# A mixture-of-experts stage: every expert over every token, against sorted blocks of 256 token-expert pairs

## Time and profile before

| | before |
|---|---|
| time, median of 3 runs (lowest to highest) | 5206.05 us (5194.42 to 5213.03) |
| time of the profiled execution | 5206.18 us |
| its span | 5204.4 us |
| busy: TensorE matmul, VectorE, ScalarE, GpSimd | 4209.8, 3052.3, 2473.7, 1839.1 us |
| stretch 780 to 910 us, within the stage: busy TensorE, VectorE, ScalarE, GpSimd | 123.85, 53.55, 39.67, 38.67 of 130 us |
| granted TensorE clock in that stretch, share of full speed | 0.96 |
| granted clock in 390 to 520 us, another stage | 0.75 |
| data moved by DMA in the execution | 149.33 MB |

### The profile page before, as it was taken

How to read it: one execution, slowest core, us unless ns; L and a number is a source line. 1 busy time by engine, 2 the same in 40 slices (tenths; PEclk the granted TensorE clock), 3 DMA queues, 4 the chain that set the end, 5 groups by cost and what they waited for, 6 DMA issues and landing times. The chain is left out here.

```text
span 5204.4 us, 85209 instructions
## 1 busy us (share of the span) xinstructions
PE 4209.8 (81%) x30996; PEld 3110.5 (60%) x30996; DVE 3052.3 (59%) x5824; ACT 2473.7 (48%) x5055; POOL 1839.1 (35%) x1408
## 2 busy tenths in 40 slices
PE   7535599999772357699889988998898899889988
PEld 3212377777330133577667766776677677667766
DVE  3454344443659785676567656665675567557755
ACT  1262233322333323566556645655565566546654
POOL 0000022222000000576067606750775077507750
PEclk8677699999785578899999989999999999999989
DMA  0000011110000000211111111101111111111111
GB/s 26 18 0 7 13 49 40 40 40 1 13 17 0 16 0 8 74 39 24 42 27 39 22 42 31 37 20 42 33 37 25 36 32 36 33 30 34 34 33 57
DMA packets 52218, 149.33 MB, mean 29 GB/s; under 512 B 10739, under 2 KB 13006, under 8 KB 47566
## 3 DMA queue, kind: packets, MB, share of 16 engines
q1 hardware_dynamic: 51799, 143.89, 9.9%
HBM read 90.06 MB, written 4.27 MB: 18 GB/s over the span
## 5 line engine op out<-in xcount | busy, mean ns | idle before, releaser
L1893 PE MATMUL la_proj_ps<-layer_wa,la_xs 128*128 128x512 f32 x3456 | 953.8, 412 | 102.7 <-DVE la_xs L2105 97.3
L1893 PEld LDWEIGHTS la_proj_ps<-layer_wa,la_xs 128*128 128x128 f32 x3456 | 614.5, 191 | 219.2 <-DVE la_xs L2105 102.5
L2086 POOL TENSOR_TENSOR la_rot<-la_rot,la_rb 128x512 f32<-128x512 f32 x384 | 496.2, 1292 | 543.4 <-DVE la_rb L2125 543.4
L2089 POOL TENSOR_TENSOR la_rn<-la_norm,la_minus_half 128x8 f32<-128x8 f32 x384 | 645.6, 1681 | 0.0
L2049 ACT ACTIVATE la_pr<-la_s_ps,la_nb 128x128 f32<-128x128 f32 x1536 | 439.3, 368 | 302.4 <-DVE la_nb L2138 302.4
L2138 DVE TENSOR_REDUCE la_nb<-la_s_ps 128x4 f32<-128x512 f32 x384 | 265.7, 692 | 486.1 <-PE la_s_ps L1938 484.2
L2268 PE MATMUL lf_gu<-lf_xh,layer_wf 128*128 128x512 f32 x1152 | 407.6, 416 | 44.2 <-DVE lf_xl L2384 44.2
L2094 POOL TENSOR_TENSOR la_rot<-la_rot,la_rn 128x512 f32<-128x512 f32 x384 | 401.2, 1045 | 30.1
L642 POOL TENSOR_TENSOR moe_hgw<-moe_hg,moe_share 128x512 f32<-128x512 f32 x144 | 190.9, 1325 | 506.9 <-ACT moe_hg L611 495.5
L2006 ACT ACTIVATE la_sq<-la_proj_ps 128x512 f32<-128x512 f32 x384 | 229.6, 598 | 222.7 <-PE la_proj_ps L1893 219.1
L1987 PE MATMUL la_t_ps<-la_oT,layer_wa 128*128 128x256 f32 x2304 | 307.6, 292 | 8.5 <-DVE la_oT L2158 8.5
(11 more groups left out here) (413 smaller groups left out, 9556.4 us busy)
## 6 DMA issues: line engine op xcount, KB each, us to landing
la_vm<-la_vt SPq DMA_DIRECT2D x186, 260.0 KB, 2.9
lf_raw<-in_l_wqkv SPq DMA_DIRECT2D x72, 256.0 KB, 2.7
moe_raw<-in_moe_w SPq DMA_DIRECT2D x9, 1536.0 KB, 7.5
la_raw<-in_l_w SPq DMA_DIRECT2D x54, 256.0 KB, 2.7
moe_share<-expert_weights SPq DMA_DIRECT2D x9, 1024.0 KB, 4.7
layer_tabs<-in_rotary SPq DMA_DIRECT2D x7, 1024.0 KB, 4.8
lf_raw<-in_l_wo SPq DMA_DIRECT2D x24, 256.0 KB, 3.0
first_raw<-in_l_wqkv SPq DMA_DIRECT2D x3, 1024.0 KB, 4.9
```

The source lines that it names most:

```text
L1893: last = nc.tensor.matmul(proj_ps[:, n % 2], xs[p][:, t % 2, c, :], W.wq(q, c, first, 512), start=(c == 0 and k == 0), stop=(c == C - 1 an ...
L2086: nc.gpsimd.tensor_tensor(part, part, rb[:, j % 2], ALU.add).then_inc(sum_ok, 1)
L2089: nc.gpsimd.tensor_tensor(dst, norm2[:, t % 2, j, :], minus_half[:, :], ALU.pow).then_inc(pow_ok, 1)
```

```diff
+BT = 256
+BJ = BT // P
+NB = TOPK * T // BT + NE - 1
 def router(...):
-            sp.dma_start(w_dram, wT[0:NE + 1, :]).then_inc(stored, 16)
...
+                for n in range(NT // 2):                       # TensorE turns the tokens to rows
+                    for i in range(2):
+                        for c in range(C):
+                            last = nc.tensor.transpose(xt_ps[:, n % 2, i, c * P:(c + 1) * P],
+                                                       XN[:, c, t * P:(t + 1) * P], K.ident[:, :])
+                pe.wait_ge(marked, 1)
+                nc.tensor.matmul(tot_ps[:, :, :], K.ones[:, :], marks[:, :, :], start=True, stop=True)
+                nc.tensor.matmul(rank_ps[:, :, :], earlier, marks[:, :, :], start=True, stop=False, ...)
+                for n in range(1, NT):
+                    last = nc.tensor.matmul(rank_ps[:, n:NT, :], K.ones[:, :], marks[:, 0:NT - n, :], ...)
...
+                # VectorE: some 20 small operations on [128, 16, 8] or less, each waiting for the last
+                own(tr(count, tot_ps[:, :, :].rearrange("p t e -> p e t"), AX.X, ALU.add))
...
+                nc.vector.tensor_copy(slots[:, :, :], slot_f[:, :, :])
...
+                nc.vector.tensor_copy(owner[:, :], owner_f[:, :])
+def load_owned(sp, raw, we_dram, owner, b, loaded):
+    e = sp.value_load(owner[0:1, b:b + 1], min_val=0, max_val=NE - 1)
+    sp.dma_start(raw[:, (b + 1) % 2, :], we_dram[ds(e, 1)].rearrange("o p w -> p (o w)")).then_inc(loaded, 16)
+def shared_expert(...):          # the old steps k for one expert, without the GpSimd product
+            def _(pool):
+                pool.wait_ge(x_cleared, 16)
+                for t in range(T // P):
+                    for k in range(TOPK):
+                        nc.gpsimd.indirect_dma_start(
+                            x_dram, bass.IndirectOffsetOnAxis(ap=slots[:, k, t:t + 1], axis=0),
+                            xt[:, t, :], None).then_inc(scattered, 16)
+                pool.wait_ge(scattered, 16 * TOPK * (T // P))
...
+def expert_blocks(...):
+        N = NB * FC
+            def _(sp):
+                for b in range(NB + 4):
+                    if b < NB:
+                        if b >= 2:
+                            sp.wait_ge(turned, b - 1)
+                        sp.dma_start(xb[:, b % 2], rows_of(x_dram, b)).then_inc(x_ok[b % 2], 16)
+                    if 1 <= b < NB:
+                        if b >= 3:
+                            sp.wait_ge(wl_ok, PIECES * (b - 2))
+                        load_owned(sp, raw, we_dram, owner, b, raw_ok[b % 2])
+                    if b >= 4:
+                        n = b - 4
+                        sp.wait_ge(y_ok, n + 1)
+                        sp.dma_start(rows_of(y_dram, n), y_sb[:, n % 2]).then_inc(stored[n % 2], 16)
+            # TensorE
+                turn(0)
+                for k in range(N + 2):
+                    if k < N:
+                        up(k)           # waits for prod k-2; 12 matmuls of 256 columns
+                    if k % FC == 1 and k // FC + 1 < NB:
+                        turn(k // FC + 1)
+                    if k >= 2:
+                        down(k - 2)     # waits for low k-2; 6 matmuls of 256 columns
+            # ScalarE
+                for k in range(N + 3):
+                    b, i = divmod(k, FC)
+                    if k < N:
+                        silu(k)
+                    if 1 <= k <= N:
+                        take_high(k - 1)
+                    if b + 1 < NB:
+                        if i == 2:
+                            x_high(b + 1)
+                        else:
+                            w_high(b + 1, min(i, PIECES - 1))    # first waits for raw_ok of b+1; 1024 columns
+                    if i == 2 and b >= 1:
+                        take_y(b - 1)
+            # VectorE: product(k), take_low(k - 1), then x_low or w_low, in the same places
...
+def combine_experts(...):
+                for t in range(NT):                              # GpSimd
+                    if t >= RING:
+                        pool.wait_ge(got[t % RING], 16 * TOPK)
+                    for k in range(TOPK):
+                        nc.gpsimd.indirect_dma_start(yg[:, t, k, :], None, y_dram,
+                            bass.IndirectOffsetOnAxis(ap=slots[:, k, t:t + 1], axis=0)).then_inc(got[t % RING], 16)
...
+                # ScalarE scales one row, VectorE adds the other (256 columns each), TensorE turns, VectorE adds to X
 def flamingo(...):
+                sp.wait_ge(filled, 1)
+                sp.dma_start(x_dram.rearrange("(p n) d -> p n d", p=P), bc(zeros[:, :], 1, [P, NB * BT // P, D])
+                             ).then_inc(x_cleared, 16)
```

More of the change, by code:

```diff
@@ L20 @@
 F32R = mybir.dt.float32r
+I32 = mybir.dt.int32
 ABSMAX = bass.bass_isa.ReduceOp.absmax
@@ L394, with router @@
 WE = 2 * C * FE + FC * D
-def router(nc, K, XN2, gw, iota, w_dram, tag):
+BT = 256
+BJ = BT // P
+NB = TOPK * T // BT + NE - 1
+SORT = P + NE * NE + NB
+def router(nc, K, XN, XN2, gw, iota, sort, route, tag):
     NT = T // P
+    slots, share, owner, xt = route
     with ExitStack() as s:
@@ L407, in router @@
         rest = sb("rest", [P, NT, NE])
-        pick = sb("pick", [P, 2, NT, NE])
+        pick = sb("pick", [P, TOPK, NT, NE])
+        marks = sb("marks", [P, NT, NE])
         tmp = sb("tmp", [P, NT, NE])
+        place = sb("place", [P, NT, NE])
         col = sb("col", [P, 6, NT])
-        w9 = sb("w9", [P, NT, NE + 1])
-        wT = sb("wT", [P, T])
+        slot_f = sb("slot_f", [P, TOPK, NT])
+        per_e = sb("per_e", [P, 4, NE])
+        below = sb("below", [P, NE, NE])
+        over = sb("over", [P, NB, NE])
+        owner_f = sb("owner_f", [P, NB])
         lg_ps = s.enter_context(nc.psum_tensor(f"{tag}_lg", [P, NT, NE], F32))
-        wT_ps = s.enter_context(nc.psum_tensor(f"{tag}_wT_ps", [P, T], F32))
+        rank_ps = s.enter_context(nc.psum_tensor(f"{tag}_rank", [P, NT, NE], F32))
+        tot_ps = s.enter_context(nc.psum_tensor(f"{tag}_tot", [P, NT, NE], F32))
+        xt_ps = s.enter_context(nc.psum_tensor(f"{tag}_xt", [P, 2, 2, D], F32))
         full = [P, NT, NE]
-        with semaphores(nc, tag, "logits", "exped", "maxed", "weights", "turned", "copied",
-                        "stored", "own") as (logits, exped, maxed, weighted, turned, copied,
-                                             stored, dve_own), \
-                nc.Block(no_gpsimd_drain=True) as block:
-            @block.sync
-            def _(sp):
-                sp.wait_ge(copied, 1)
-                sp.dma_start(w_dram, wT[0:NE + 1, :]).then_inc(stored, 16)
-                sp.wait_ge(stored, 16)
+        earlier = sort[:, 0:P]
+        lower = sort[:, P:P + NE * NE].rearrange("p (e f) -> p e f", f=NE)
+        number = sort[:, P + NE * NE:SORT]
+        with semaphores(nc, tag, "logits", "exped", "maxed", "marked", "ranked", "turned", "copied",
+                        "own") as (logits, exped, maxed, marked, ranked, turned, copied, dve_own), \
+                nc.Block(no_gpsimd_drain=True) as block:
             @block.tensor
@@ L432, in _ @@
                 last.then_inc(logits, 1)
[L433 to L437, removed]
+                for n in range(NT // 2):
+                    if n >= 2:
+                        pe.wait_ge(copied, n - 1)
+                    for i in range(2):
+                        t = 2 * n + i
+                        for c in range(C):
+                            last = nc.tensor.transpose(xt_ps[:, n % 2, i, c * P:(c + 1) * P],
+                                                       XN[:, c, t * P:(t + 1) * P], K.ident[:, :])
+                    last.then_inc(turned, 1)
+                pe.wait_ge(marked, 1)
+                nc.tensor.matmul(tot_ps[:, :, :], K.ones[:, :], marks[:, :, :], start=True, stop=True)
+                nc.tensor.matmul(rank_ps[:, :, :], earlier, marks[:, :, :], start=True, stop=False,
+                                 skip_group_check=True)
+                for n in range(1, NT):
+                    last = nc.tensor.matmul(rank_ps[:, n:NT, :], K.ones[:, :], marks[:, 0:NT - n, :],
+                                            start=False, stop=(n == NT - 1), skip_group_check=True)
+                last.then_inc(ranked, 1)
             @block.scalar
@@ L442, in _ @@
                 nc.scalar.activation(prob[:, :, :], rest[:, :, :], ACT.Exp).then_inc(exped, 1)
+                for n in range(NT // 2):
+                    act.wait_ge(turned, n + 1)
+                    nc.scalar.activation(xt[:, 2 * n:2 * n + 2, :], xt_ps[:, n % 2], ACT.Copy).then_inc(copied, 1)
             @block.vector
@@ L472, in _ @@
                 own(nc.vector.reciprocal(col[:, 5, :], col[:, 5, :]))
[L473 to L478, removed]
@@ L481, in experts @@
-def experts(nc, K, X, XN, XH, XL, raw, w_dram, we_dram, gate, tag):
+                for n in range(TOPK):
```

(239 more changed lines are left out.)

293 lines of the change are left out of this document (146 added, 147 removed).

## The result

| | before | after |
|---|---|---|
| time, median | 5201.38 us (4 runs, 5194.42 to 5213.03) | 4895.27 us (4 runs, 4890.1 to 4901.26) |
| ratio, with its 95% interval | | 0.9405 (0.9391 to 0.9419) |
| span of the profiled execution | 5204.4 us | 4889.4 us |

The kernel is 306 us faster. The prediction, 4990 us with a range of 4920 to 5085 us, had the side right and the gain too small by 30%.

The account below looks back on a forecast made before the run. TensorE was taken to bound the stage. Shared expert 71, 23 blocks 276, gather 65 and router 10 us sum to 422 us in place of 637, 215 us less: 4990 us, range 4920 to 5085 us.

Parts of the forecast that it names:

- The dense stage is bound by TensorE: Dense stage of nine experts: TensorE sets the time, about 637 us, at 0.246 us a matmul.
- the shared expert, predicted at 71 us: Shared expert, kept by the change: a ninth of the dense stage's TensorE time, 71 us.
- A block takes 12 us: Routed blocks: TensorE's work of about 10 us plus a small wait gives 12 us each, 276 us for 23.
- the sum: New stage: shared expert 71, blocks 276, gather 65 and router 10 us, 422 us in place of 637.
- The wait of 2 us a block: Each routed block: small wait for its weights, with the register load before it, raising about 10 us to 12.
- a landing of 7.5 us against a lead of about 7.5 us: Block weights: 1.5 MB lands in 7.5 us, issued about three steps, 7.5 us, before ScalarE wants them.
- The worry: Block weight loads: issued only about 7.5 us before ScalarE wants them, they were expected to cause a small wait per block.
- TensorE needs 9.4 us a block: Routed block: 72 matmuls take 9.4 us, about 10 with four turns; ScalarE's and VectorE's splitting fits under 10 us.
- The gather takes 65 us: Gather of 32 indirect DMAs at the end: exposed, 86 us one after another, taken as 65 us with the tail.
- The router costs 10 us more: Router: some 20 more dependent operations and transposes, new and exposed, about 10 us.
- The scatter lies under the shared expert: Scatter: hidden under the shared expert if one indirect DMA takes about 2 us.
- GpSimd's product was not the bound: Dense stage: GpSimd's product did not set the time, so its removal gives nothing by itself.

Follow-up runs that it names:

- run 64: The changed kernel with its block stage run over 64 blocks instead of 23, the added ones repeating earlier blocks: 5268.99 us, 1.0137 of the dense kernel.

## Why the gain was forecast and came out larger

**The main cause: TensorE computes fewer columns.** The dense form put 8 x 2048 = 16384 token columns through the routed experts, the sorted form 23 x 256 = 5888, and in both TensorE sets the pace in the main. With the blocks run 64 times, as many columns as the dense form had, the changed kernel took 5268.99 us, 67 us more than the kernel before. The 41 blocks of difference are 373.7 us, 9.11 each, and 373.7 - 67.4 is the measured 306 us.

The 67 us are what the form costs, and the traces place them: the gather 44.7 us (949.6 to 994.3), the edges of the block stage 6.5 and 5.9 us (725.7 to 732.2, 943.7 to 949.6), and 64 blocks of 9.11 us against 567 us for eight dense experts (659.8 to 1226.5), 16 us; the earlier start of the first product, 654.2 instead of 659.8, takes 5.6 us off.

Point by point:

- *The dense stage is bound by TensorE, 637 us for 2592 matmuls.* Right in the main; the shared expert, predicted at 71 us, took 71.5 (654.2 to 725.7). But the 0.246 us of a matmul is not all TensorE's work: at a granted clock of 1.00 they came at 0.229 us (537 in 122.8 us), which makes 594 us. The other 44 or so are waits where a pair of experts or the shared one ends and the next begins (12.3 us for the low part, 13.7 at the entry), and matmuls at the lower clock around them.
- *A block takes 12 us, 10 of TensorE's work and a small wait of ScalarE for its weights: 276 us for 23.* This is the step that failed. The stretch from the end of the shared expert to the first gather took 223.9 us, which is 52 of the 88 us by which the sum was too large. The wait of 2 us a block, 46 us in all, did not come: ScalarE waited 0.4 us for loads in 23 blocks. From one load to the next a block is 9.07 us, 0.9 less than TensorE's 10, which makes 21 us; and 15 us at the slow first block and at the two edges, for which the sum had no term, go the other way. The 2 us were not worked out: a landing of 7.5 us against a lead of about 7.5 us leaves only the register load before it. The measured landing is 6.6 us (median, 6.1 to 8.4). The 7.5 was the median of all nine loads of the dense form; the eight of its stage, where two loads and a 1 MB broadcast were issued within 1.1 us, landed in 9.3. The lead is 8.2 us, and what releases the load is not the turning of a block, as forecast, but VectorE's last split out of its slot: SyncE waited 135.6 us for those splits in the blocks, and 11.0 us for turns. From the free slot to the issue 0.7 us pass, 0.27 of them for reading the owner. The worry was near the mark all the same: with the weights loaded twice, 11.1 us to the landing, ScalarE waited 41 us and the kernel took 31 us more.
- *TensorE needs 9.4 us a block and with four turns about 10; the splitting on ScalarE and VectorE fits below.* Right in kind, and high by 0.9: with 0.12 us between matmuls the 72 take 8.6 us and the turns 0.4. The 9.4 came from a row of 3.12 us for 24 matmuls, which runs to the end of the last one and not to the start of the next. VectorE is busy 161.78 of 211.30 us in the blocks, ScalarE 147.90. With a third of the products left out the kernel was 35 us faster, which shows that TensorE set the pace; it then waited 15.3 us for VectorE, which was busy 153 of 178 us.
- *The gather takes 65 us.* It took 44.7: 32 times 1.25 us, plus the last landing and its way through ScalarE, VectorE and TensorE. The term was taken down, without a row, from the 86 us of landings one behind the other; a landing does take 2.7 us, but landings overlap, and what counts is how often GpSimd issues one. The Trainium skill, "DMA: Bandwidth & Descriptors", section "Anatomy of one DMA — SWDGE (gpsimd) path", gives about 2.0 us plus bytes over 436e3 for a DMA issued by GpSimd, an estimate of 2.3 us for these 128 KB, and says that the fixed part is mostly completion latency and not setup. The trace agrees in kind: a landing takes 2.7 us, and landings overlap. It differs on setup, which is not small: 0.95 us of GpSimd for each 128 rows.
- *The router costs 10 us more.* It cost none: turns and counting matmuls took TensorE from 3.57 to 9.42 us in the same 16.1 us. The first split now covers one token group before the first matmul, not all four, and begins at 648.6 instead of 649.8 us, so products start 5.6 us earlier. Sum of the terms: predicted 422 us, measured 71.5 + 223.9 + 44.7 - 5.6 = 334.5, which is 88 of the 95 us by which the forecast of 4990 us was too high.
- *The scatter lies under the shared expert.* Right: its last DMA is issued at 691 us, the shared expert ends at 725.7.
- *GpSimd's product was not the bound, so its removal gives nothing by itself.* Not quite: left out of the dense kernel alone it gave 24 us (0.9953, 0.9937 to 0.9969), 20.7 of them inside the stage of the profiled execution. The steps of the dense stage run out five times, and there TensorE waits for the end of the chain that the product lengthens. Without it these waits fell from 12.3 to 3.3 us, and the same matmuls were busy 11.6 us less, at a granted clock of 0.98 instead of 0.97. The steps of the sorted blocks run out once, with one wait of 0.5 us for the low part. Against the 306 us it is small, and the run with as many columns as before shows that the sorted form has no gain without the fewer columns.

## What to carry to other kernels

Where TensorE is the bound and most of the columns are multiplied by zero, count columns, not bytes: here sorting cut the routed columns to 36%, and loading 23 sets of weights cost ScalarE 0.4 us of waiting, because each 1.5 MB load had some 8.2 us of lead for 6.6 us of landing. Before charging a wait for a load, work out from the program the moment that its slot comes free and the moment of the first reader, and set the landing against that lead. A chain of indirect DMAs is priced by the distance between issues, not by landings.

## What the runs showed of the hardware

- An indirect DMA of 128 rows of 1 KB holds GpSimd for 0.95 us (gather) or 0.96 us (scatter), and the gathers begin 1.25 us apart while each lands in 2.7 us.
- FP32R matmuls of 256 columns start 0.12 us apart, each with other weights, through 211 us of blocks at a granted clock of 0.99; matmuls of 512 columns in the dense stage came at 0.229 us (537 in 122.8 us, granted clock 1.00). So half the width cost about 5% more per column, 0.469 against 0.447 ns.
- The 1.5 MB loads land in 6.6 us while the DMA engines are 62% busy in the blocks. In the stage of the kernel before, where two of them and a 1 MB broadcast were issued within 1.1 us, the median of the eight was 9.3 (6.1 to 12.5).
